# A fused graph layer with attention and eight experts on one core: first expert tiles planned from eleven of thirteen blocks, and a new order of work where attention hands over to the experts

**Profile.** The page is one execution under the profiler, slowest core; times in us unless marked ns, Lnnn a source line. Parts: engine busy times, 40 slices in busy tenths (PEclk is TensorE's granted clock), DMA queues, the critical chain, the costliest instruction groups (busy, mean ns, idle before and its releaser), DMA issues.

```text
span 929.6 us, 22459 instructions
## 1 busy us (share of the span) xinstructions
PE 812.1 (87%) x8297; PEld 551.8 (59%) x8297; DVE 708.1 (76%) x1517; ACT 552.9 (59%) x869; POOL 262.2 (28%) x300
## 2 busy tenths in 40 slices
PE   3679999999998877999988899998999987699980
PEld 2458888888886753545445444453454335588870
DVE  5879999999998458888776877868775234777763
ACT  3668888888887652546655344534456765466650
POOL 3510000000000670002317444144103330676761
PEclk9889999999998998999999999999999999899995
DMA  9303464355353236999950001000000001122215
GB/s 320 138 2 148 158 243 191 149 216 227 148 188 128 41 80 200 154 152 150 149 106 1 1 28 39 7 2 24 14 1 1 26 10 50 47 76 63 77 49 220
DMA packets 57637, 93.51 MB, mean 101 GB/s; under 512 B 4749, under 2 KB 49001, under 8 KB 53691
## 3 DMA queue, kind: packets, MB, share of 16 engines
q1 hardware_dynamic: 53754, 85.20, 34.1%
q0 software_dynamic: 3776, 6.88, 2.2%
HBM read 63.60 MB, written 24.27 MB: 95 GB/s over the span
## 4 chain that ended last, share of the span: by engine, by line
PE 47%; DVE 29%; issue 14%; ACT 4%; POOL 4%; DMA 1%; SPq 0%; DVEq 0%; POOLq 0%; ACTq 0%
PE ps L1598 9%; PE ps L1580 9%; DVE cm L1086 7%; PE ps L1609 7%; PE ps L1768 6%; DVE U L981 6%; PE ps L1543 6%; DVE tmp L974 5%; PE ps L1781 3%; PE ps L1468 1%; POOL tmp L541 1%; POOL half_bytes L545 1%; PE ps L1624 1%; DVE half_bytes L950 1%; POOL slot_outs L646 1%
## 5 line engine op out<-in xcount | busy, mean ns | idle before, releaser
L799 ACT ACTIVATE tmp<-ps 128x1024 f32<-128x1024 f32 (+1 forms) x182 | 179.9, 992 | 188.6 <-PE ps L1580 159.6
L1086 DVE TENSOR_REDUCE cm<-ps 128x2 f32<-128x512 f32 (+1 forms) x364 | 222.0, 663 | 68.9 <-PE ps L1543 57.0
L1468 PE MATMUL ps<-half_bytes 128*128 128x256 f16 x1014 | 140.1, 276 | 1.4 <-DVE half_bytes L950 1.4
L1481 PE MATMUL ps<-Qs,U 128*128 128x257 f16 x676 | 131.8, 275 | 4.5 <-DVE U L981 2.8
L1483 PE MATMUL ps<-Qs,U 128*128 128x129 f16 x676 | 122.6, 221 | 0.0
L1598 PE MATMUL ps<-tmp,V 128*32 128x256 f32 (+1 forms) x1456 | 114.9, 387 | 8.2 <-ACT tmp L799 4.4
L720 ACT ACTIVATE tmp<-ps 128x512 f32<-128x512 f32 x169 | 100.9, 597 | 33.5 <-PE ps L1468 32.7
L974 DVE SCALAR_TENSOR_TENSOR tmp<-adj_bytes,tmp 128x512 f32<-128x512 int32 x169 | 115.4, 683 | 3.4 <-ACT tmp L720 2.8
L1543 PE MATMUL ps<-Ks,Qs 128*128 128x256 f16 (+1 forms) x728 | 109.9, 272 | 8.7 <-DVE cm L1086 5.3
L1580 PE MATMUL ps<-Qs,Ks 128*128 128x512 f16 (+1 forms) x364 | 111.5, 380 | 5.8 <-DVE U L1121 4.4
L981 DVE TENSOR_TENSOR U<-tmp,U 128x512 f16<-128x512 f32 x169 | 115.3, 682 | 0.1
(11 more groups left out here) (182 smaller groups left out, 1072.8 us busy)
## 6 DMA issues: line engine op xcount, KB each, us to landing
adj_bytes<-in_adj SPq DMA_DIRECT2D x26, 1664.0 KB, 10.0
slot_rows<-blank SPq DMA_DIRECT2D x6, 2405.0 KB, 42.1
half_bytes<-in_w SPq DMA_DIRECT2D x3, 1536.0 KB, 9.5
Qs<-slot_rows SPq DMA_DIRECT2D x33, 130.0 KB, 2.2
adj_bytes<-in_rope SPq DMA_DIRECT2D x1, 3328.0 KB, 12.0
Qs<-half_bytes SPq DMA_DIRECT2D x24, 64.0 KB, 2.0
slot_outs<-Qs POOLq DMA_INDIRECT x66, 2.7
X<-in_x SPq DMA_DIRECT2D x2, 512.0 KB, 7.6
```

Of the source, the lines that this page charges most:

```text
L799: act.activation(dst, pair, ACT.Exp, scale=SCALE).then_inc(e_ready, 1)
L1086: dve.tensor_reduce(cm[:, t, 2 * g:2 * g + 2, j:j + 1].rearrange("p h j -> p (h j)"), row_bank(a_seen)[:, 0:2 * keys].rearrange("p (h k) - ...
L1468: ins = pe.matmul(ps[:, m % GRING, w * BT:(w + 1) * BT], qa[:, 0, jt * P:(jt + 1) * P], ka[:, 1, i * BT:(i + 1) * BT], start=(k == 0), sto ...
L1481: pe.matmul(bank[:, 0:HW16], Gh[m % GRING][:, at:at + P], H16[:, 2 * j + w, :], start=(j == 0 and w == 0), stop=False, skip_group_check=True)
```

**Starting point.**

| | us |
|---|---|
| median of 3 runs (lowest to highest) | 931.97 (930.56 to 933.83) |
| the profiled execution's own time | 931.4 |
| its span in the trace | 929.6 |
| TensorE matmul busy | 812.1 |
| VectorE busy | 708.1 |
| ScalarE busy | 552.9 |
| GpSimd busy | 262.2 |

**Reference program.**

```python
def reference(x, adj, ...):
    x = x + _L0_gnn_ref(_layernorm(x), adj, Wq, Wk)
    x = x + _L0_ffn_ref(_layernorm(x)[None], ...)[0]

def _L0_ffn_ref(x, ln1_w, ln2_w, wq, wk, wv, wo, router_w, w1, w2, w3):
    h = _rmsnorm(x, ln1_w)
    q, k, v = ...                      # 4 heads, 2 key heads, rotated
    scores = einsum('bhtd,bhsd->bhts', q, k) / sqrt(HD)
    scores = where(causal, scores, -1e30)
    y = softmax(scores) @ v
    x = x + y @ wo.T
    flat = _rmsnorm(x, ln2_w)
    probs = softmax(flat @ router_w.T)
    tp, ti = top_k(probs, 2)
    tp = tp / (sum(tp) + 1e-09)
    weights = sum(tp[..., None] * one_hot(ti, NE), axis=1)
    for e in range(NE):
        hh = silu(flat @ w1[e].T) * (flat @ w3[e].T)
        out = out + weights[:, e:e + 1] * (hh @ w2[e].T)
    return x + out
```

**Patch.** Two blocks of fills instead of three come before the first attention tile, and the others are spread evenly so that a block's are issued three tiles (two for the first) ahead of the block's first tile. The first twelve slots are planned from eleven blocks, and loaded once the rows of those are scattered. The first two slots are turned by TensorE and copied by ScalarE within the last attention block (six and four tiles before its end). Between attention and the experts, the order on every engine is new: VectorE takes the gates of the first slots first and spreads the last block's normalization, choices, ranks and plan over the turns of slots 0 to 5; ScalarE loads its tables for the root and the exponential in two turns of the loop, with four loads instead of three; the last block's routing on TensorE uses bank 7, where the turned slots lie, instead of 6. The results of the first twelve slots are scaled by ScalarE instead of VectorE. The definitions of `slots_turned`, `silu`, `gated_highs` and `turn_slots` move up; `turn_slots` gets a wait for the router's reads.

```diff
@@ -289,7 +289,13 @@
 
         def fills_issued(n):
 
-            return min(fills_up_to(NB), fills_up_to(AHEAD) + 12 * n // 5)
+            n0, f0 = 0, fills_up_to(AHEAD)
+            for b in range(AHEAD, NB):
+                n1, f1 = tile_number(b, 0) - (2 if b == AHEAD else 3), fills_up_to(b + 1)
+                if n <= n1:
+                    return f0 - (f0 - f1) * (n - n0) // (n1 - n0)
+                n0, f0 = n1, f1
+            return f0
@@ -333,7 +339,7 @@
             return min(7, slots(i) - 1)
 
         LAST = NB - 1
-        AHEAD = 3
+        AHEAD = 2
@@ -403,10 +409,16 @@
             return ps[:, 6, 256 * (s % 2):256 * (s % 2) + 256]
 
         LATER = len(GROUPS) - 1
-        COUNTED = group_start(LATER - 1) + chosen_at(LATER - 1) + 5
+        COUNTED = group_start(LATER - 2) + chosen_at(LATER - 2) + 5
+        COUNTED_TO = GROUPS[LATER - 2][1]
+        TURNED_AHEAD = [tile_number(LAST, slots(LAST) - 6), tile_number(LAST, slots(LAST) - 4)]
+        BY_ACT = EARLY
 
         def last_rows():
             return ps[:, 6, :]
+
+        def last_route():
+            return ps[:, 7, :]
@@ -492,7 +504,7 @@
                 sp.dma_start(Si[:, k, :, :], slot_rows[bass.ds(row, BT), :].rearrange("(t p) c -> p t c", t=2)
                              ).then_inc(s_in[k], 16)
             sp.wait_ge(early_ready, 1)
-            sp.wait_ge(scattered, 16 * 4 * LAST)
+            sp.wait_ge(scattered, 16 * 4 * COUNTED_TO)
             for s in range(EARLY):
                 load_slots(s)
@@ -647,14 +659,16 @@
                                             Y[s % RESULTS][:, t, :], None,
                                             bounds_check=2 * TP - 1, oob_is_err=False).then_inc(y_out[s % RESULTS], 16)
             place_rows(LATER)
+            scatter_results(0)
+            scatter_results(1)
+            scatter_results(2)
             f_scaled(LATER, LAST)
             f_halves(LATER, LAST)
             x_add(LATER, LAST)
-            scatter_results(0)
-            scatter_results(1)
+            scatter_results(3)
             for t in range(2 * LAST, NT):
                 scatter_rows(LATER, t)
-            for s in range(2, SLOT_TILES):
+            for s in range(4, SLOT_TILES):
                 scatter_results(s)
@@ -824,6 +838,30 @@
                 act.wait_ge(gate_ready, g + 1)
                 act.activation(R[4][:, t0:t1, :], R[4][:, t0:t1, :], ACT.Exp).then_inc(act_step, 1)
 
+            def slots_turned(s):
+                act.wait_ge(ft_turned, s + 1)
+                wait(act, hid_done, s + 1 - TURNED)
+                act.activation(FT[s % TURNED], turned_slots(s), ACT.Copy).then_inc(ft_done, 1)
+
...
+            def scaled_early(s):
+                k = s % RESULTS
+                act.wait_ge(y_done, s + 1)
+                if s >= RESULTS:
+                    act.wait_ge(y_out[k], 32 * (s // RESULTS))
+                for t in range(2):
+                    ins = act.activation(Y[k][:, t, :], slot_result(s)[:, t * C:(t + 1) * C], ACT.Copy,
+                                         scale=Sf[:, s % SLOTS_AHEAD, t, C + 1:C + 2])
+                ins.then_inc(y_scaled, 1)
+
             for i in range(NB):
                 for k in range(slots(i)):
                     exp_tile(i, k)
@@ -840,43 +878,33 @@
                         load_table(ACT.Exp)
                     if d is not None and d == chosen_at(g) + 1:
                         likely(g)
+                    if n in TURNED_AHEAD:
+                        slots_turned(TURNED_AHEAD.index(n))
             out_copy(LAST)
...
             silu(0)
             slots_turned(2)
             gated_highs(0)
             silu(1)
             slots_turned(3)
             gated_highs(1)
-            load_table(ACT.Sqrt)
-            roots(XR + 3 + LATER, 1, 2 * GROUPS[LATER][0], NT)
-            load_table(ACT.Exp)
-            likely(LATER)
-            load_table(ACT.Silu)
             for s in range(SLOT_TILES):
                 if s + 2 < SLOT_TILES:
                     silu(s + 2)
                 if s + 4 < SLOT_TILES:
                     slots_turned(s + 4)
+                if s < BY_ACT:
+                    scaled_early(s)
                 if s + 2 < SLOT_TILES:
                     gated_highs(s + 2)
+                if s == 1:
+                    load_table(ACT.Sqrt)
+                    roots(XR + 3 + LATER, 1, 2 * GROUPS[LATER][0], NT)
+                    load_table(ACT.Silu)
+                if s == 2:
+                    load_table(ACT.Exp)
+                    likely(LATER)
+                    load_table(ACT.Silu)
 
@@ -1173,7 +1201,7 @@
             def keep_logits(b):
                 nonlocal a_seen
                 dve.wait_ge(a_ready, a_seen + 1)
-                bank = row_bank(a_seen) if b < LAST else last_rows()
+                bank = row_bank(a_seen) if b < LAST else last_route()
                 link(dve.tensor_copy(LG[:, 2 * b:2 * b + 2, :], bank[:, 0:2 * NE].rearrange("p (t e) -> p t e", t=2)))
@@ -1241,7 +1269,8 @@
                 link(dve.tensor_reduce(at2[:, t0:t1], r[1], X, ALU.add))
                 for k, at_ in enumerate((at1, at2)):
                     link(dve.tensor_copy(slot_of[:, t0:t1, k], at_[:, t0:t1]))
-                dve.sem_inc(slots_ready, 1)
+                if g < LATER:
+                    dve.sem_inc(slots_ready, 1)
@@ -1277,11 +1306,12 @@
             def early_plan():
 
                 nonlocal a_seen
-                full_of = wide[:, 72:72 + NE * LAST].rearrange("p (e k) -> p e k", e=NE)
+                full_of = wide[:, 72:72 + NE * COUNTED_TO].rearrange("p (e k) -> p e k", e=NE)
                 link(dve.memset(used[:, :], 0.0))
                 dve.wait_ge(a_ready, a_seen + 1)
-                link(dve.tensor_tensor(full_of, row_bank(a_seen)[0:1, 0:NE].unsqueeze(2).to_broadcast([1, NE, LAST]),
-                                       steps[:, 1:NB].unsqueeze(1).to_broadcast([1, NE, LAST]), ALU.is_ge))
+                link(dve.tensor_tensor(full_of, row_bank(a_seen)[0:1, 0:NE].unsqueeze(2).to_broadcast([1, NE, COUNTED_TO]),
+                                       steps[:, 1:COUNTED_TO + 1].unsqueeze(1).to_broadcast([1, NE, COUNTED_TO]),
+                                       ALU.is_ge))
                 dve.sem_inc(rows_read, 1)
                 a_seen += 1
                 link(dve.tensor_reduce(tiles, full_of, X, ALU.add))
@@ -1312,6 +1342,10 @@
                 link(dve.tensor_tensor(more, used[:, 1:NE + 1], used[:, 0:NE], ALU.subtract))
                 link(dve.scalar_tensor_tensor(out=jump, in0=more, scalar=float(BT), in1=jump, op0=ALU.mult, op1=ALU.add))
                 tiles_upto()
+
+            def later_plan():
+
@@ -1367,9 +1401,6 @@
             for t in range(2):
                 inverse_sums(LAST, t)
                 normal_last(t)
-            add_output(LAST)
-            out_moments(LAST)
-            mean_squares(LATER)
 
@@ -1392,27 +1423,37 @@
                 ins.then_inc(y_scaled, 1)
             gate(0)
             gated_rest(0)
+            add_output(LAST)
+            gate(1)
             weighted_turn(LAST)
-            gate(1)
-            keep_logits(LAST)
-            first_choice(LATER)
             gated_rest(1)
-            inverse_roots(LATER)
-            scaled_logits(LATER)
-            second_choice(LATER)
             for s in range(SLOT_TILES):
                 if s + 2 < SLOT_TILES:
                     gate(s + 2)
-                scaled_result(s)
+                if s >= BY_ACT:
+                    scaled_result(s)
+                if s == 0:
+                    keep_logits(LAST)
+                    first_choice(LATER)
+                if s == 1:
+                    second_choice(LATER)
                 if s + 2 < SLOT_TILES:
                     gated_rest(s + 2)
                 if s == 0:
-                    shares(LATER)
-                if s == 1:
+                    out_moments(LAST)
+                    mean_squares(LATER)
+                if s == 2:
+                    inverse_roots(LATER)
+                    scaled_logits(LATER)
                     slots_of(LATER)
                     plan_counts()
-                if s == 2:
+                if s == 3:
+                    shares(LATER)
+                    dve.sem_inc(slots_ready, 1)
+                if s == 4:
                     slot_plan()
+                if s == 5:
+                    later_plan()
@@ -1649,7 +1690,9 @@
                 nonlocal a_filled
                 pe.wait_ge(turned_read, P4N + b + 1)
                 wait(pe, rows_read, a_filled - 2)
-                bank = row_bank(a_filled) if b < LAST else last_rows()
+                if b == LAST:
+                    pe.wait_ge(ft_done, 5)
+                bank = row_bank(a_filled) if b < LAST else last_route()
                 for t in range(2):
@@ -1665,7 +1708,9 @@
                 n = t1 - t0
                 pe.wait_ge(mask_ready, g + 1)
                 wait(pe, rows_read, a_filled - 2)
```

(63 more changed lines are left out.)

**Effect.** The kernel needs nearly the same time, 0.42% less.

| | us | ratio to before, 95% interval |
|---|---|---|
| before, median of 14 | 932.75 (930.56 to 934.22) | |
| changed, median of 14 | 928.75 (926.49 to 931.47) | 0.9958 [0.9947, 0.9969] |
| span of the profiled execution, before and changed | 929.6 and 927.3 | |

The account below looks back on a forecast made before the run. The prediction took VectorE's row maxima to hold up attention's start, router work the first gates, and TensorE to set the pitch afterwards. It summed 932 - 5 - 9 = 918 us and forecast 919 us, range 910 to 929.

Parts of the forecast that it names:

- first term: Start of attention: the third block's twelve row maxima leave the front, gaining 5 us.
- 7 us of row maxima in front of attention: Before the first value tile: twelve maxima of the third block, 0.61 us each on VectorE; 5 us counted as gained.
- the moved work: First attention tiles: the third block's maxima remain to be done there, so 5 of the 7 us count as gained.
- The strongest way to the other side: Attention and turn: maxima come onto the path and ScalarE's work eats the turn's gain, 939 us; chance of slower 0.12.
- Its first half: Attention: fills end three tiles before their block's scores, putting maximum, transposes and negated maximum onto the path, about 1.5 us.
- its second half: Turn to the experts: four table loads and the scaling on ScalarE eat the gain of the turn.
- The second term: Turn from attention to the experts: 4 us and 5 us, together 9 us gained.
- 4 us of the gap: Between the last attention tile, 772.8, and first hidden rows, 776.54: two turned tiles move into attention, gaining 4 us.
- 5 us of the surplus: First gates: router work makes six tiles 10.8 us longer than the later pitch; gates first gains half, 5 us.
- the other half of the surplus: First gates: kept by a fourth table load, ranks waiting for a turned tile, and the thirteenth tile's tighter load.
- TensorE sets the same pitch later: Experts after the turn: TensorE keeps its pitch of 3.42 us a tile, so the turn's gain is kept.

**Why the prediction was wrong in its first term and too high in its second.**

**The main cause.** The whole change took 928.75 us against 932.75 (0.9958), 4.0 us less, where the forecast was 919 (910 to 929). The measured time lies within that range, at its upper end; the gain is less than a third of the forecast. The forecast had two terms, 5 us from attention's earlier start and 9 us at the turn from attention to the experts (they make 918, and 919 was forecast). The first gave nothing: with the fills of before put back and everything else as changed, the kernel took 926.56 us against 932.08 (0.9955 [0.9934, 0.9976]), the same ratio. ("Fills" are the scores from which each block's row maxima are found beforehand.) So all of the gain comes from the rest of the change: the new order at the turn, with the slots turned ahead, the plan from eleven blocks and the results scaled by ScalarE, which were not taken apart. The new plan of the fills put into the kernel before alone cost 6.4 us (938.48 against 932.08).

**The step that failed: that of the 7 us of row maxima in front of attention, 5 are gained.** That the last of three blocks of row maxima leaves the front was right: attention's first value tile ran 5.9 us earlier. But the work was moved, not removed, and TensorE has little idle time to take it in (38.9 of 40 us busy between 400 and 440 in the kernel before). The changed kernel's attention was 7.0 us ahead of the kernel before at its third tile, and ended 3.5 us behind. At tile 140 of 182, counted from 0, it was 8.0 us ahead on paper, but owed 24 fills that the old plan had done by then. With the new fills alone, and the weights' load of the next paragraph issued earlier, doing these 24 cost 8.0 us, from 7.0 us ahead to 1.0 behind; in the changed kernel the same stretch cost 12.3 us, as the plan of the first experts' slots stood in it. The forecast took off 2 us for the moved work. The ten fills owed at the third tile are 3.5 us, by an estimate of 0.35 each. What its sum put at nothing is that maxima come onto the path: in the first tile of the third block, whose maxima no longer stand in front, 3.4 us of the head start went at once, in both kernels. At the thirteenth tile the changed kernel was 1.6 us ahead with four fills owed, so next to nothing was left long before the last block. What the new fills would be worth with neither the plan nor the weights' load in their way stays open: with the load issued earlier that kernel took 931.06 us (0.9998 of before), but this move holds back other transfers, and in its trace attention lost 3.3 us at tiles 58 to 60, where the granted clock was 0.50, the lower of its two levels (1.2 of 2.4 GHz), from 495 to 500 us.

**The step that was missing: what an earlier attention runs into.** The prediction followed TensorE, VectorE and ScalarE in attention, and no transfer. The load of the experts' third weights lay behind 14.4 MB in the same queue, six transfers that blank the buffer of the experts' rows. With the fills of before it landed between 6.7 us ahead of its use and 0.65 us behind it, as the blanking ran at 152 or 139 GB/s. With attention six microseconds earlier, in the kernel with the new fills alone, ScalarE waited 10.7 us for it and TensorE 5.8 us. With the load issued ahead of the last two blanking transfers that kernel went from 938.48 us (1.0064 of before) to 931.06 (0.9998): so this wait is what made the new fills alone a loss. The fall of the granted clock behind the wait is not what was won, as the clock was 0.50 from 495 to 500 us with and without it. In the whole change the wait was 4.5 us in the profile and cost 0.8 us of the head start, and moving the load made no difference that can be told (0.9950 against 0.9958).

**The strongest way to the other side: maxima on the path at eleven blocks, with ScalarE's work eating the gain of the turn, 939 us.** Its first half, priced at about 1.5 us at 11 blocks without a row behind it, showed in the traces at the third block (3.4 us) and at the last; its second half did not show, as the turn gained. At the last block, the plan from eleven blocks put 3.9 us of small operations on VectorE between the block's maxima and their negation, and TensorE waited 2.86 us ahead of the scores. With the fills of before, the same plan in the same tile cost attention nothing (0.6 us ahead at tile 140 and at tile 158): the harm came with the last of the new fills, which end beside it. With the plan two tiles later that wait was gone, yet the kernel took 931.65 us (1.0004), with a wait for the weights of 7.8 us. With the load moved too it took 926.98 us, against 927.90 with the load moved and the plan left. What the plan's place is worth stays open within these runs.

**The second term: 4 us of the gap and 5 us of the surplus at the turn.** The direction held, the size was too large: all but the fills was worth 5.5 us (926.56 against 932.08), where 9 had been counted. The gap ahead of the first hidden rows is gone (0.2 us instead of 3.8), and the seventh slot's silu started 8.4 us earlier after the end of attention (30.8 instead of 39.2 us). But 2.7 of these were given back by the thirteenth (54.3 instead of 60.0), and 5.7 us were left at the end of the span (151.1 instead of 156.8). The trace shows where: the second half of the plan now runs on VectorE within the slots' turns, ahead of a gate, and TensorE waits for that gate:

```profile
818.12 0.17 DVE L1350 SCALAR_TENSOR_TENSOR plan<-used,counts 1x21 int32<-1x21 f32 x1
818.52 0.96 DVE L1408 TENSOR_TENSOR tmp<-ps,tmp 128x768 f32<-128x768 f32 x1 [0.23 <-DVE plan L1350]
...
820.37 2.14 PE L1815 MATMUL ps<-Qs,adj_bytes 128*128 128x256 f16 x18 [1.64 <-DVE tmp L1408]
...
823.25 0.40 PE L1763 MATMUL ps<-tab,Qs 128*128 128x128 f16 x4 [0.75 <-DMA Qs<-slot_rows]
```

The last of these lines is the thirteenth slot, turned 0.75 us late for its load. The prediction had named that load among what keeps the other half of the surplus; it had no wait for the plan. That these two waits make up the 2.7 us is read from the trace, and no run shows it.

That TensorE sets the same pitch later held: 3.44 us a slot against 3.42.

**What to carry to other kernels.**

When work is put off from the front of a stage into the stage, take the work still owed, at the price it has inside, from the head start, and look for each place where that work now stands ahead of a deadline; where the engines are nearly full there, little or nothing is left. Before a stage is made to start earlier, list the transfers that it meets on its way with their landing times. A chain of small operations that is brought forward is to be checked against each deadline of its engine around the new place.

**What was not expected of the hardware.**

The blanking transfers, 14.4 MB written from one small tile in rows of 520 bytes, ran at 152 GB/s between 400 and 440 us in the profile of the kernel before, at 145 in that of the changed kernel and at 135 to 139 in the six experiments; the transfers are the same, and the traces don't show what sets the rate. A load of 1.5 MB issued behind them at 464.1 had its packets moved from 483.0 to 490.8; issued at 458.0, ahead of the last two of them, from 459.0 to 464.9. In the three kernels in which the last two blanking transfers were so put off, TensorE stood still for 0.6 to 2.6 us within 491 to 496 us, waiting for nothing that the trace shows; what it waited for is open.
